# A transformer layer on 8 cores: the modulation matmuls cut into quarters between layer-norm tiles, and a second buffer in the last stage

## What was changed

`emit_mod_jb`, which emitted a block of 16 chunks, becomes `emit_mod_chunk`, which emits four chunks of a block (a quarter) and, at the fourth quarter, the four copies to `mod_row`. The four quarters of block 0 still stand before the tiles; the other 20 are spread over the tile loop. In the last stage `h2tm` and `y_buf` get two slots, tiles alternate between two pairs of `PS` banks, and a tile's transposes wait for the tile two before instead of the one before. The store's place in ScalarE's list is unchanged.

```diff
-    y_buf = _place(nc, r245, "y_buf", [128, D], F32, 16 * KB)
-    h2tm = _place(nc, r245, "h2tm", [128, D], F32, 24 * KB)
+    h2tm = _place(nc, r245, "h2tm", [128, 2, D], F32, 0)
+    y_buf = _place(nc, r245, "y_buf", [128, 2, D], F32, 16 * KB)
...
-    def emit_mod_jb(jj):
-        lms = [0, 0, 0, 0]
-        for dc in range(DC):
+    _mod_lms = [0, 0, 0, 0]
+
+    def emit_mod_chunk(jj, dcq):
+        for dc in range(dcq * 4, dcq * 4 + 4):
...
-        for q in range(4):
-            mod_evac[4 * jj + q] = s_op(
+        if dcq == 3:
+            for q in range(4):
+                mod_evac[4 * jj + q] = s_op(
...
-    emit_mod_jb(0)
+    units = [(jj, q) for jj in range(NJJ) for q in range(4)]
+    ui = 0
+    for _ in range(4):
+        emit_mod_chunk(*units[ui]); ui += 1
...
-    next_jb = 1
     for tc in range(NTC):
         emit_h1_tc(tc)
-        if tc % 5 == 2 and next_jb < NJJ:
-            emit_mod_jb(next_jb)
-            next_jb += 1
-    while next_jb < NJJ:
-        emit_mod_jb(next_jb)
-        next_jb += 1
+        while ui * 32 <= (tc + 1) * len(units) and ui < len(units):
+            emit_mod_chunk(*units[ui]); ui += 1
+    while ui < len(units):
+        emit_mod_chunk(*units[ui]); ui += 1
...
     for tc in range(8):
+        sl = tc % 2
         hv = []
         for grp in range(4):
-            w = [("sV", s3b_v), ("sV", proj_v), ("sV", last_v6)]
+            w = [("sV", s3b_v), ("sV", proj_v), ("sT", pj_done),
+                 ("sV", last_v6.get(tc - 2, 0))]
             if grp >= 2:
                 w.append(("sS", hv[grp - 2]))
+            elif tc >= 2:
+                w.append(("sS", h2tm_done[tc - 2]))
...
-                lm = mm(PS[:, grp % 2, j * 128:(j + 1) * 128],
+                lm = mm(PS[:, sl * 2 + grp % 2, j * 128:(j + 1) * 128],
...
-            hv.append(s_op(lambda e, grp=grp: e.copy(
-                h2tm[:, grp * 512:(grp + 1) * 512], PS[:, grp % 2, :]),
+            hv.append(s_op(lambda e, grp=grp, sl=sl: e.copy(
+                h2tm[:, sl, grp * 512:(grp + 1) * 512],
+                PS[:, sl * 2 + grp % 2, :]),
                 inc=True, waits=[("sT", lm)]))
...
```

More of the change, by code:

```diff
@@ L322, in emit_mod_jb @@
             for q in range(4):
[L323 to L327, removed]
-        for q in range(4):
-            mod_evac[4 * jj + q] = s_op(
[L330 to L333, removed]
+                _mod_lms[q] = mm(PS[0:1, q, :], sfm[:, dc:dc + 1],
+                                 wdst[:, q * 512:(q + 1) * 512],
+                                 start=(dc == 0), stop=(dc == DC - 1),
+                                 inc=True, waits=w2 if q == 0 else ())
+            wm_slot_mm[sl] = _mod_lms[3]
+        if dcq == 3:
+            for q in range(4):
+                mod_evac[4 * jj + q] = s_op(
+                    lambda e, q=q, jj=jj: e.copy(
+                        mod_row[0:1, jj * 2048 + q * 512:jj * 2048 + (q + 1) * 512],
+                        PS[0:1, q, :]),
+                    inc=True, waits=[("sT", _mod_lms[q])])
     NTC = H1_TILES
@@ L1037, in build_program @@
     st_marks = {}
-    last_store = 0
-    last_v6 = 0
+    last_v6 = {}
+    h2tm_done = {}
+    pj_done = B.n("sT")
     for tc in range(8):
+        sl = tc % 2
         hv = []
         for grp in range(4):
-            bank = None
-            w = [("sV", s3b_v), ("sV", proj_v), ("sV", last_v6)]
+            w = [("sV", s3b_v), ("sV", proj_v), ("sT", pj_done),
+                 ("sV", last_v6.get(tc - 2, 0))]
             if grp >= 2:
                 w.append(("sS", hv[grp - 2]))
+            elif tc >= 2:
+                w.append(("sS", h2tm_done[tc - 2]))
             lm = 0
@@ L1061, in build_program @@
-        v2 = v_op(lambda e: e.tensor_add(h2tm[:, :], y_buf[:, :], pb_b[:, :]),
+        h2tm_done[tc] = hv[-1]
+        v1 = v_op(lambda e, tc=tc, sl=sl: e.scalar_tensor_tensor(
+            y_buf[:, sl, :], proj_out[:, tc, :], 1.0, h2tm[:, sl, :],
+            ALU.mult, ALU.add), inc=True, waits=[("sS", hv[-1])])
+        v2 = v_op(lambda e, sl=sl: e.tensor_add(h2tm[:, sl, :], y_buf[:, sl, :],
+                                                pb_b[:, :]),
                   inc=True, waits=[("sV", v1)])
-        v_op(lambda e: e.tensor_mul(y_buf[:, :], h2tm[:, :], h2tm[:, :]),
+        v_op(lambda e, sl=sl: e.tensor_mul(y_buf[:, sl, :], h2tm[:, sl, :],
+                                           h2tm[:, sl, :]),
@@ L1064, in build_program @@
              waits=[("sV", v2)])
-        v3 = v_op(lambda e: e.reduce_sum(rrms_s[:, 0:1], y_buf[:, :], AX),
+        v3 = v_op(lambda e, sl=sl: e.reduce_sum(rrms_s[:, sl * 2:sl * 2 + 1],
+                                                y_buf[:, sl, :], AX),
                   inc=True)
[L1067 to L1076, removed]
+        s1 = s_op(lambda e, sl=sl: e.activation(
+            rrms_s[:, sl * 2 + 1:sl * 2 + 2], rrms_s[:, sl * 2:sl * 2 + 1],
+            AF.Sqrt, bias=consts[:, 1:2], scale=consts[:, 2:3]),
+            inc=True, waits=[("sV", v3)])
@@ new lines, in build_program @@
+        v4 = v_op(lambda e, sl=sl: e.reciprocal(
+            rrms_s[:, sl * 2 + 1:sl * 2 + 2], rrms_s[:, sl * 2 + 1:sl * 2 + 2]),
+            inc=True, waits=[("sS", s1)])
+        s2 = s_op(lambda e, sl=sl: e.activation(
+            y_buf[:, sl, :], h2tm[:, sl, :], AF.Identity,
+            scale=rrms_s[:, sl * 2 + 1:sl * 2 + 2]),
+            inc=True, waits=[("sV", v4)])
+        v5 = v_op(lambda e, sl=sl: e.tensor_mul(h2tm[:, sl, :], y_buf[:, sl, :],
+                                                s3_b[:, :]),
@@ L1077, in build_program @@
                   waits=[("sS", s2)])
-        xw = [(f"sSt{tc % 2}", st_marks.get(tc - 2, 0))]
-        v6 = v_op(lambda e, tc=tc: e.tensor_add(
-            xout[:, tc % 2, :], h2tm[:, :], x2[:, tc, :]),
+        xw = [(f"sSt{sl}", st_marks.get(tc - 2, 0))]
+        v6 = v_op(lambda e, tc=tc, sl=sl: e.tensor_add(
+            xout[:, sl, :], h2tm[:, sl, :], x2[:, tc, :]),
             inc=True, waits=xw)
-        last_v6 = v6
+        last_v6[tc] = v6
         B.op("scalar",
-             lambda e, tc=tc: e.dma_start(
+             lambda e, tc=tc, sl=sl: e.dma_start(
@@ L1085, in build_program @@
                  out=bass.AP(yout, tc * 128 * D, [[D, 128], [1, D]]),
-                 in_=xout[:, tc % 2, :]),
-             inc=(f"sSt{tc % 2}", 16), waits=[("sV", v6)], auto=False)
+                 in_=xout[:, sl, :]),
+             inc=(f"sSt{sl}", 16), waits=[("sV", v6)], auto=False)
         st_marks[tc] = 16 * (tc // 2 + 1)
```

## What the kernel has to compute

```python
mod = (silu(c) @ wmod).reshape(2, 6, 1, 2048)        # wmod: 2048 x 12288, fp32
sa, ca, ga, sb, cb, gb = mod[:, 0], ..., mod[:, 5]   # ga, gb kept at least 0.25 from zero
h = layernorm(x) * (1 + ca) + sa                     # x: 2 x 4096 x 2048
x = x + ga * attention(h)                            # 16 heads, 8 kv heads, wo
h = layernorm(x) * (1 + cb) + sb
w = top2_softmax(h @ router_w)                       # 8 experts, all computed
moe = sum_e w[e] * silu(h @ expert_w[e] + expert_b[e])
y = h + moe @ proj_w + proj_b
x = x + gb * (norm_w * y / sqrt(mean(y * y) + 1e-6))
```

## The kernel as it stood

| | us |
|---|---|
| time, median of 2 runs (range) | 4108.43 (4106.36 to 4110.49) |
| the profiled execution's own time | 4115.3 |
| its span, slowest core | 4113.8 |
| TensorE matmul busy | 2739.5 (67%) |
| VectorE busy | 1101.3 (27%) |
| ScalarE busy | 1031.3 (25%) |
| chain that ended last: PE / ACT / DVE / DMA | 52% / 17% / 16% / 7% |

### Its profile

How to read it: one execution, slowest core, us unless ns; L and a number is a source line. 1 busy time by engine, 2 the same in 40 slices (tenths; PEclk the granted TensorE clock), 3 DMA queues, 4 the chain that set the end, 5 groups by cost and what they waited for, 6 DMA issues and landing times.

```text
span 4113.8 us, 46349 instructions; the slowest of 8 cores (4091.3 to 4113.8 us)
## 1 busy us (share of the span) xinstructions
PE 2739.5 (67%) x17695; PEld 1448.6 (35%) x17938; DVE 1101.3 (27%) x2102; ACT 1031.3 (25%) x1282; POOL 292.2 (7%) x372
## 2 busy tenths in 40 slices
PE   4344316585767676776868576449999999996630
PEld 1111114252433444443535242224444444442220
DVE  2333361212120202021111222541322332331146
ACT  1111132524325160706051430221211111110022
POOL 1001000000000000000000000001111111111100
PEclk9555558897979797888979778669999999998855
DMA  8777631001010101020100036417888888873301
GB/s 162 149 149 149 138 81 14 8 6 16 6 16 6 16 3 20 1 21 1 20 2 11 1 62 134 72 16 68 77 69 69 68 68 68 75 62 41 41 31 51
DMA packets 374556, 212.84 MB, mean 52 GB/s; under 512 B 326210, under 2 KB 350786, under 8 KB 367170
## 3 DMA queue, kind: packets, MB, share of 16 engines
q0 software_dynamic: 343568, 151.05, 33.6%
q1 hardware_dynamic: 29618, 50.43, 4.0%
q10 hardware_dynamic: 1152, 8.39, 0.5%
HBM read 352.48 MB, written 8.39 MB: 88 GB/s over the span
## 4 chain that ended last, share of the span: by engine, by line
PE 52%; ACT 17%; DVE 16%; DMA 7%; issue 6%; POOL 1%; DVEq 1%; ACTq 0%; POOLq 0%
PE p L224 40%; ACT pt L662 14%; PE ps L224 12%; DMA wm_bf<-wmod 5%; DVE bno L349 2%; DVE h L403 2%; DMA pslab<-proj_w 1%; DVE kg L508 1%; DVE sc L581 1%; DVE u_ring L366 1%; DVEq L1105 1%; ACT h L457 1%; DVE pt L571 1%; DMA wo_bf<-wo_t 1%; DVE h L855 1%
## 5 line engine op out<-in xcount | busy, mean ns | idle before, releaser
L224 PE MATMUL p<-h,webf 128*128 128x512 bf16 x4010 | 897.7, 384 | 14.5 <-DVE wbc L294 9.6
L662 ACT ACTIVATE pt<-ps,bias_g,consts 128x1024 bf16<-128x1024 f32 x512 | 616.0, 1203 | 138.2 <-PE ps L224 98.5
L224 PEld LDWEIGHTS p<-h,webf 128*128 128x128 bf16 x4096 | 404.4, 99 | 506.2 <-issue 35.3
L224 PE MATMUL p<-vtm,pt 128*128 128x129 bf16 x4096 | 343.9, 231 | 193.8 <-ACT pt L662 193.4
L224 PEld LDWEIGHTS p<-vtm,pt 128*128 128x128 bf16 x4096 | 266.6, 103 | 433.9 <-issue 432.6
L957 ACT ACTIVATE silu_r<-p,befm 128x512 bf16<-128x512 f32 x256 | 175.9, 687 | 753.3 <-PE p L224 741.1
L224 PE MATMUL p<-h,qkvbf 128*128 128x512 bf16 x992 | 259.1, 403 | 92.1 <-ACT h L457 37.1
L224 PE MATMUL ps<-qg,kg 128*128 128x512 bf16 x928 | 312.7, 418 | 10.4 <-ACT bias_g L611 3.6
L971 DVE TENSOR_TENSOR tmp_bf<-silu_r,wbc 128x512 bf16<-128x512 bf16 x224 | 155.0, 692 | 543.2 <-ACT silu_r L957 531.6
L224 PE MATMUL p<-ident,u_ring 128*128 128x128 bf16 x640 | 74.6, 310 | 321.8 <-DVE u_ring L366 244.3
L224 PE MATMUL ps<-wm_bf,sfm 128*1 128x512 bf16 x384 | 162.5, 579 | 131.3 <-DMA wm_bf<-wmod 131.3
(11 more groups left out here) (141 smaller groups left out, 2050.8 us busy)
## 6 DMA issues: line engine op xcount, KB each, us to landing
webf<-expert_w POOLq DMA_DIRECT2D x128, 512.0 KB, 9.3
xst<-xb SPq DMA_DIRECT2D x48, 1024.0 KB, 5.8
wm_bf<-wmod POOLq DMA_DIRECT2D x96, 512.0 KB, 9.8
qkvbf<-wq_t POOLq DMA_DIRECT2D x32, 256.0 KB, 4.5
wo_bf<-wo_t POOLq DMA_DIRECT2D x32, 256.0 KB, 16.4
pslab<-proj_w POOLq DMA_DIRECT2D x32, 256.0 KB, 10.2
yout<-xout ACTq DMA_DIRECT2D x8, 1024.0 KB, 3.9
qkvbf<-wk_t POOLq DMA_DIRECT2D x16, 256.0 KB, 5.4
```

The costliest lines, as they stand in the source:

```text
L224: e.matmul(o, l, r, start=st, stop=sp), inc=inc, waits=waits)
L662: em = s_op(lambda e, sb=sb, g=g: e.activation(pt[:, sb, :], PS[:, sb * 2:(sb + 1) * 2, :], AF.Exp, bias=bias_g[:, g % 2:g % 2 + 1], scale ...
```

## Forecast, written ahead of the run

VectorE ruled the opening's tiles; from the sixth on, DMA was to become the limit (311 us against 267). 4108 minus 141 (opening) minus 5 (last stage) gave about 3962 us, range 3925 to 4010.

## On the chip

The edit saved 3.4% of the run time.

| | before | after |
|---|---|---|
| ratio of times, 95% interval | 1 | 0.9657 (0.9645 to 0.967) |
| the profiled execution's own time, us | 4115.3 | 3968.9 |
| its span, slowest core, us | 4113.8 | 3967.3 |
| mean span of the 8 cores, us | 4102.5 | 3961.2 |
| end of the opening (the 96 small matmuls start), mean of 8 cores, us | 597.6 | 461.4 |

Undisturbed executions took 3967 to 3969 us; six of the eleven timed after the change ran with the cores of one die at a lower granted clock and are left out of the ratio, and they pull the median of all to 4068.95 us.

A forecast was written before the change was run, and what follows sets the result against it.

The forecast's parts named there:

- Transfers that move under VectorE's work: Opening, tile loop: wmod quarters load while tiles compute until DMA is the limit; of 205 us of blocks, 44 stay.
- The way it could have brought nothing: Opening: quarters still wait 12 us after each tile, 240 us replacing 205, about 4140 us; chance of same 0.05, slower 0.01.
- The 311 us of transfers for the 26 tiles behind the sixth: Opening, from the sixth tile: 19 quarters x 12.0 + 26 tiles x 3.2 us of DMA, against 267 us of VectorE.
- The 20 us for the copies to mod_row: Opening: five copies of finished mod rows on in-order ScalarE hold up the next tile's sqrt, 4 us each.
- The sum of the opening: Whole opening stage: gain of 205 - 44 (DMA limit) - 20 (copies) = 141 us.
- 40.9 and 10.27 us apiece: Opening before the change: a block of wmod chunks takes 40.9 us, a tile 10.27 us ruled by VectorE.
- The last stage: Last stage, second buffers: TensorE transposes early, the store still waits for xout; about 0.7 us a tile, 5 in seven tiles.

## Review

### Why the prediction was right, and which terms were off

**The main cause.** The kernel is 3.4% faster because the opening no longer takes turns between moving wmod and normalizing x. Before, the five blocks of 16 chunks inside the tile loop stopped VectorE while DMA ran full (175 GB/s landed), and the tiles left DMA at a share of 0.31. With four chunks after most tiles DMA's share stays at 0.99 in a round of both, and VectorE works under it. The opening ended at 597.6 us on the mean core before and ends at 461.4 now: 136 of the 141 us by which the mean span of the cores fell. With the opening's change alone and the old last stage the ratio was 0.967; with the whole change it is 0.966. A higher granted clock of TensorE does not explain it: at 1.00 (2.4 GHz) as at 0.50 (1.2 GHz) a tile by itself took 10.3 us, and chunks by themselves landed at 172 to 175 GB/s.

**Transfers that move under VectorE's work: right.** The prediction took it that a quarter's chunks land while the tiles compute, until DMA itself is full. Two runs bear it out from both sides. With three quarters of the later wmod loads left out, and every matmul kept, the opening fell by another 73 us to 391.6 and a tile took VectorE's 10.27 us. With the same chunks taken eight at a time the opening went back up to 547.5 us and the ratio to 0.985, because the four slots hold only half of a stop (the chunks that TensorE takes between two tiles). With four slots, stops of 4, 8 and 16 chunks ended the opening at 464, 548 and 599 us: a stop should take no more chunks than can be loaded ahead. That a different number of slots would move this limit with it was not tried.

**The way it could have brought nothing: it did not.** The fear was that TensorE, which works in order, would stand for a quarter's full 12 us after each tile, with VectorE idle. The chain of one 52.0 us round does hold 30.5 us of waiting for chunks on their way, but VectorE was busy for 16.4 of these 30.5 us (9.5 of 17.3 and 6.9 of 13.2), with the evacuation of one tile and the statistics of the next. A round is only 52.0 - 4 x 10.27 = 10.9 us longer than its four tiles, 3.6 us a quarter and not 12.

**The 311 us of transfers for the 26 tiles behind the sixth: too short.** It was worked out as 12.0 us a quarter and 3.2 us a tile of x, each from a stretch in which the other hardly moved. A round of three quarters and four tiles should then take 48.8 us; it takes 52. The two kinds together landed 202 GB/s, not the 10.5 MB / 48.8 us = 215 GB/s that the sum of the two supposes. With the copies to mod_row put behind the next tile's sqrt, those tiles took 338 us (121.9 to 460.2), 27 more than the term; the longer rounds make up some 20 of the 27 (19 quarters, 3.2 us in three). In bytes read, wmod alone came at twice its 175 GB/s, since fp32 is read and bf16 landed (the profile counts 512 KB a chunk): 350 GB/s. A round reads 3 x 4.2 + 4 x 1.05 = 16.8 MB in 52 us, or 323 GB/s.

The Trainium skill, "HBM Reference", section "Specifications (TRN2)", gives a core about 358 GB/s when both cores of a memory domain stream. This trace comes close with its 350 and agrees; by that figure the opening's 134 MB of wmod and x would take an estimated 375 us at least, and it takes 461. The Trainium skill, "DMA: Bandwidth & Descriptors", section "Issuing engines are not separate DMA queues", says that transfers started by different engines end up on the same 16 DMA engines and interleave. The trace agrees: in the opening a wmod chunk, started by GpSimd, took a median of 12.7 us to land against 9.8 before, and a tile of x, started by SyncE, 10.9 against 5.7.

**The 20 us for the copies to mod_row: too long.** ScalarE does run in order, but a tile held up while DMA is full only lets the slots fill, and the next quarter is waited for less: of the six rounds behind the sixth tile only one took longer for the copies, 56.1 us where the others took 51.3 to 53.0. With the copies behind the next tile's sqrt the opening came down from 464.3 to 460.2 us: 4 us on this core, 6.5 on the mean of the cores.

**The sum of the opening: close in part by luck.** The errors of the copies and of the transfers have opposite signs, 16 and 27 us, and leave the stretch behind the sixth tile 11 us longer than forecast (342 and not 331). The stretch before was longer too: from the transposes at 183.78 us to the end of the opening at 599.10, four blocks and 24 tiles took 415.3 us, where 40.9 and 10.27 us apiece make 410.1. That gives 5 us back, so the 141 us came out as 135 between the two profiled cores and 136 on the mean of the cores, and the kernel at 3968 us where 3962 were forecast.

**The last stage: right in kind, half the size.** Forecast was a gain of 0.7 us a tile. A tile went from 21.12 to 20.81 us, so 7 x 0.31 = 2 us in all. As foreseen, ScalarE issues the store, which waits for xout, ahead of the next tile's copies, so those can't start early. What was left out is that the issue itself (0.34 us on ScalarE's queue) now stands between xout and the first copy; before, it ran while TensorE transposed. The first copy starts 0.56 us after the end of xout instead of 0.87.

### What to carry to other kernels

Where two jobs with different limits take turns in one stage, read DMA's share and the compute engine's busy time stretch by stretch: shares of 1.04 and 0.31 in turn say more than their mean. Then cut the job that waits for data into pieces no larger than the buffers that can be filled ahead, and slip them between the pieces of the other; larger pieces gave back more than half of the gain here. Price the merged stage by the fuller resource, and take off some per cent of its rate for the mixture (here 323 GB/s read in place of 350). A hold-up on an in-order engine costs little while another resource is full: the copies here cost 4 to 7 us, where 20 were feared.

### What the runs showed that was not expected

DMA engines with a share near 1 moved less when two kinds of transfer were mixed: 323 GB/s read in a round of wmod and x together, against 350 with wmod alone. The share itself was 0.99 against 1.04, which would account for 5 of the 8% if the rate goes with the share. Whether the mixture itself costs anything was not tried.
